# Four graph layers on one core: the third layer's closing batch norm, residual and layer norm moved into the fourth layer

## The chip, the cores and the metric

The kernel runs on one core of a Trainium2 chip. The metric is the device time of one execution in microseconds (us), the median of three runs. The engines are TensorE (PE), VectorE (DVE), ScalarE (ACT), GpSimd (POOL) and SyncE (SP), which here only issues DMAs. Each engine works through its own program in order and waits at semaphores; a DMA is issued by an engine's queue (SPq, ACTq) and is carried out by 16 DMA engines.

## The reference

Eight graphs (batch 8) of N = 1024 nodes with C = 128 features each, `x` of (8, 1024, 128), all float32, share one 1024 x 1024 adjacency. Four layers follow each other, each as `x = layernorm(x + layer(x))` over the 128 features. The third and the fourth are what matters here:

```
# layer 3 (L2 in the code)
agg = A_hat @ x                         # per graph
h   = relu(batchnorm(agg.reshape(-1, d) @ W1.T + b1, g1, be1))   # 256 wide
out = batchnorm(h @ W2.T + b2, g2, be2)                          # 128 wide
x   = layernorm(x + out)
# layer 4 (L3 in the code): masked attention with 4 heads of 32 features
scores = q k^T / sqrt(32) + mask ; attn = softmax ; out = attn v
x   = layernorm(x + out)
```

`batchnorm` takes mean and variance over all 8 x 1024 nodes, so its terms are known only once every graph's product with W2 is there. From then on each graph can be finished by itself: scale and shift each feature, add `x`, layer norm over the features.

## The kernel before

All of `x` lies in SBUF as `keep.x_all`, 1024 columns for each graph (8 tiles of 128 nodes). The program is a sequence of blocks; a block ends when all engines are through with it.

**`layer2_output`** is the last block of the third layer. The hidden values `l2.hT` lie in SBUF with the features on the partitions. Its first half walks over the graphs with `over_graphs`: ACT rectifies two halves of 128 hidden features (`rectify`, L1173), ACT and DVE split them in a high and a low float32r part (L1176, L1215, L1217), PE multiplies by W2, which is split too, with three matmuls of 512 columns for each of two halves of nodes and two of features (L1152, 12 a graph), ACT adds the bias on the way out of PSUM into `oT` (L1185), DVE takes the statistics (L1226). Then come the terms of the batch norm (L1085 to L1093). The second half walks over the eight graphs again: ACT scales and shifts `oT` into `z` (L1194), PE turns it with eight transposes (L1160), DVE adds `x` (L1233) and takes the layer norm's statistics (L123, L127), POOL works out the terms (L174 to L179, one of them a power, L177), ACT normalises eight tiles into `keep.x_all` (L186).

**`layer3`** is the last block. It goes through 32 steps a graph with `walk`: for step `st`, PE turns the exponentials of step `st` (L1438, eight transposes into the two banks of `pE`), forms the scores of step `st + 3` (L1455), and on even steps multiplies four pairs of tiles by the values (L1469). DVE takes the masked row minimum of step `st + 2` (L1576) and empties one bank of `pE` (L1585) in three steps of four; ACT does the exponential of step `st + 1` (L1524) and empties the other bank (L1532, L1536). Every eighth step closes two tiles of nodes (`finish` on DVE at steps 1, 9, 17, 25, `statistics` at 5, 13, 21, 29, then `norm.pool` on POOL and `store` on SP at 6, 14, 22, 30). The next graph's inputs are prepared one graph ahead at the steps in `PREP`, through the one PSUM bank `p_prep`: `x` turned at 10 and 11, keys at 12 and 13, queries at 20 and 21, values at 22 and 23; POOL copies the next graph's `x` to `v_n` at step 8 (`take_x`, L1395).

SP's queue is written out in order by `step` in the block for SP: `store`, then at step 14 sixteen DMAs of keys (`stack_k`), at step 22 sixteen DMAs of half the queries (`stack_q(0)`), at step 31 sixteen more (`stack_q(1)`, L1328). What comes after `stack_q(1)` in SP's program is the next graph's step 0.

Of the kernel before, what the change touches and what calls it, by code (L numbers as in the profile page):

```python
# [188 lines left out]


# [665 lines left out]
def layer2_graph(nc, W1, b1, g1, be1, W2, b2, g2, be2, W_next, keep, l2):  # L856


    with ExitStack() as ctx:
# [4 lines left out]
        wt_f = m.sb("wt_f", [P, 2 * H])  # L864
# [44 lines left out]
        @block.scalar  # L909
        def _(act):  # L910
            for mt in range(NT):
                act.wait_ge(s["tr_done"], mt + 1)
                nc.scalar.activation(keep.a2t[:, mt, :], pt[:, mt % 4, :], ACT.Copy, scale=-1.0,
                                     accum_out=cols[:, mt:mt + 1]).then_inc(s["ev_done"], 1)
            act.wait_ge(s["w_ps"], 1)
            nc.scalar.copy(wt_f[:], pw[:]).then_inc(s["wt_done"], 1)

        @block.vector
        def _(dve):
# [22 lines left out]
            split_weights(nc, dve, ((wt_f[:, 0:H], l2.w1_hi[:], l2.w1_lo[:]), (wt_f[:, H:2 * H], l2.w2_hi[:], l2.w2_lo[:])), s["w_split"])  # L942
# [159 lines left out]
def layer2_output(nc, keep, l2):  # L1102
# [3 lines left out]
    with ExitStack() as ctx:  # L1106
        m = Mem(nc, ctx, "l2o")
        t1 = norm_tiles(m, KH)
        t2 = norm_tiles(Mem(nc, ctx, "l2p"), 1)
        stats2 = m.sb("stats2", [P, NB * HALVES * 6])  # L1110
        r_f = m.sb("r_f", [P, 2, KH, N])
        r_hi, r_lo = m.sb("r_hi", [P, 2, KH, N], F32R), m.sb("r_lo", [P, 2, KH, N], F32R)
        z = r_f[:, :, 0, :]
        y = r_f[:, :, 1, :].rearrange("p g (t c) -> p g t c", c=C)
        norm = RowNormScalar(m, NT)
        ps = [m.ps(f"ps{k}", [P, HALVES, BANK]) for k in range(2)]
        pz = [m.ps(f"pz{k}", [P, HALVES, BANK]) for k in range(2)]
        s = {n: m.sem(n) for n in ("expo_done", "passed", "own1", "var1", "rstd1", "bn1", "own2", "var2", "rstd2", "bn2", "r_done", "r_hi0", "r_hi1",
                                   "r_lo", "o_ps", "o_done", "stats", "z_done", "z_ps", "y_done")}
        oT = l2.hT[:, 0, :]  # L1120
        block = ctx.enter_context(nc.Block())

        @block.gpsimd
        def _(pool):
# [9 lines left out]

            def normalise(at):
                b, par = at(0)
                norm.pool(nc, pool, b, par)

            over_graphs(pool, 0, 0, normalise)
# [4 lines left out]
        @block.tensor  # L1144
        def _(pe):
            def product(at):
                b, par = at(0)
                for n in range(HALVES):
                    for k in range(KH):
                        pe.wait_ge(s["r_lo"], b * KH + k + 1)  # L1150
                        for i, (w, v) in enumerate(((l2.w2_hi, r_hi), (l2.w2_hi, r_lo), (l2.w2_lo, r_hi))):
                            last = nc.tensor.matmul(ps[par][:, n, :], w[:, k * P:(k + 1) * P], v[:, par, k, n * BANK:(n + 1) * BANK],  # L1152
                                                    start=k == 0 and i == 0, stop=k == KH - 1 and i == 2)
                last.then_inc(s["o_ps"], 1)

            def turn(at):
                b, par = at(0)
                pe.wait_ge(s["z_done"], b + 1)
                for t in range(NT):
                    last = nc.tensor.transpose(pz[par][:, t // 4, (t % 4) * P:(t % 4 + 1) * P], z[:, par, t * P:(t + 1) * P], keep.ident[:])  # L1160
                last.then_inc(s["z_ps"], 1)

            over_graphs(pe, 0, 0, product)
            over_graphs(pe, 0, 0, turn)

        @block.scalar
        def _(act):
            def rectify(b, par):

                if not isinstance(b, int) or b >= 2:  # L1170
                    act.wait_ge(s["o_ps"], b - 1)
# [3 lines left out]
                act.wait_ge(s["r_done"], (b + 1) * KH)  # L1175
                nc.scalar.copy(r_hi[:, par, 1], r_f[:, par, 1]).then_inc(s["r_hi1"], 1)  # L1176

            def first(at):
                if ahead := at(1):
                    rectify(*ahead)  # L1180
                if now := at(0):
                    b, par = now
                    act.wait_ge(s["o_ps"], b + 1)
                    act.sem_inc(s["passed"], 1)
                    nc.scalar.activation(oT[:, bass.ds(b * N, N)], flat(ps[par]), ACT.Identity,  # L1185
                                         bias=l2.p2[:, 0:1]).then_inc(s["o_done"], 1)

            def second(at):
                if now := at(0):
                    b, par = now  # L1190
                    if not isinstance(b, int) or b >= 2:
                        act.wait_ge(s["y_done"], b - 1)
                        act.sem_inc(s["passed"], 1)
                    nc.scalar.activation(z[:, par, :], oT[:, bass.ds(b * N, N)], ACT.Identity, bias=t2["shift"][:],  # L1194
                                         scale=t2["scale"][:]).then_inc(s["z_done"], 1)
                if behind := at(-2):
                    b, par = behind
                    norm.scalar(nc, act, y[:, par], keep.x_all[:, bass.ds(b * BC, BC)].rearrange("p (t c) -> p t c", c=C), b, par)

            act.wait_ge(s["bn1"], KH)  # L1200
            over_graphs(act, 1, 0, first)
            act.wait_ge(s["bn2"], 1)
            over_graphs(act, 0, 2, second)

        @block.vector
        def _(dve):
# [12 lines left out]
            def first(at):
                if ahead := at(1):  # L1220
                    split(*ahead)
                if now := at(0):
                    b, par = now
                    dve.wait_ge(s["o_done"], b + 1)
                    for n in range(HALVES):
                        nc.vector.bn_stats(stats2[:, bass.ds((b * HALVES + n) * 6, 6)],  # L1226
                                           oT[:, bass.ds(b * N + n * BANK, BANK)]).then_inc(s["stats"], 1)

            def second(at):
                b, par = at(0)  # L1230
                dve.wait_ge(s["z_ps"], b + 1)
                norm.wait_slot(dve, b)
                nc.vector.tensor_tensor(y[:, par].rearrange("p t c -> p (t c)"), flat(pz[par]), keep.x_all[:, bass.ds(b * BC, BC)], ALU.add)\  # L1233
                    .then_inc(s["y_done"], 1)
                dve.wait_ge(s["y_done"], b + 1)
                norm.vector(nc, dve, y[:, par], b, par)

            over_graphs(dve, 1, 0, first)
            dve.wait_ge(s["stats"], NB * HALVES)
            batch_norm_terms(nc, dve, stats2[:], l2.p2[:, 1:2], l2.p2[:, 2:3], t2, (s["own2"], s["var2"], s["rstd2"]), 0, s["bn2"])  # L1240
            over_graphs(dve, 0, 0, second)


def layer2(nc, W1, b1, g1, be1, W2, b2, g2, be2, W_next, keep):
    H = W1.shape[0]
    with ExitStack() as ctx:
# [6 lines left out]
        l2.w2_hi, l2.w2_lo = m.sb("w2_hi", [P, H], F32R), m.sb("w2_lo", [P, H], F32R)  # L1253
# [9 lines left out]
def layer3(nc, keep, out):  # L1263
# [14 lines left out]
    X, K, V, Q = range(4)  # L1278
    PREP = {10: (X, 0), 11: (X, 1), 12: (K, 0), 13: (K, 1), 20: (Q, 0), 21: (Q, 1), 22: (V, 0), 23: (V, 1)}
# [4 lines left out]
    LOADS = 16 * 4 * NH  # L1284
    with ExitStack() as ctx:
# [6 lines left out]
        v_n = [m.sb(f"v_n{k}", [P, NT, C]) for k in range(2)]  # L1292
        e_s = m.sb("e_s", [P, 4, N])
# [5 lines left out]
        norm = RowNorm(m, 2)  # L1299
        pS = [m.ps(f"pS{k}", [P, HALVES, BANK]) for k in range(2)]  # L1300
# [44 lines left out]
        def _(sp):  # L1345
# [40 lines left out]
        def _(pool):  # L1386
            for name, n in CREDIT.items():
                pool.sem_inc(s[name], n)
            norm.pool_init(nc, pool)

            def take_x(b, par):

                if not isinstance(b, int) or b > 1:
                    pool.wait_ge(s["v_ps"], (b - 1) * PAIRS + CREDIT["v_ps"])
                nc.gpsimd.tensor_copy(v_n[par][:].rearrange("p t c -> p (t c)"), keep.x_all[:, bass.ds(b * BC, BC)]).then_inc(s["x_cur"], 1)  # L1395

            def step(at, st):
                if st == 8 and (later := at(STEPS)):
# [272 lines left out]
```

## Time and profile before

| | us |
|---|---|
| median of 3 runs | 1550.33 |
| lowest and highest | 1548.39, 1551.59 |
| the profiled execution | 1547.39 |
| its span in the trace | 1545.6 |
| busy in it: PE, DVE, ACT, POOL | 1415.1, 1052.1, 926.6, 267.7 |

The rows further down come from the profiled execution. Its time is 1.8 us more than its span and 2.9 us less than the median. A start in a row counts from the span's start. The granted clock of TensorE is given as a share of 2.4 GHz; the two levels are 1.2 and 2.4 GHz, 0.5 and 1.0.

### The profile page before, as it was taken

The page shows a single profiled execution, that of the slowest core. Times are in us where ns is not written, and L with a number is a line of the kernel's source. Part 1 is how long each engine was busy: PE and PEld are TensorE (multiplying, and loading weights), DVE is VectorE, ACT ScalarE, POOL GpSimd, SP SyncE. Part 2 cuts the span into 40 slices and gives each one's busy share as a digit, 9 for nine tenths or more (in the row PEclk, how much of TensorE's full clock was granted, in tenths as well). Part 3 has the DMA queues.
Part 4 walks back from the last instruction along what each step waited for, and adds up shares of the span by engine and source line. Part 5 has one row for each costly group of instructions (what it writes and reads, how often), then busy time and mean ns, then how long its engine had stood idle before and what let it go on. Part 6 is the DMA issues. An engine that isn't in the chain of part 4 may idle for free. (4 is left out here: it accounts for less than half of the span.)

```text
span 1545.6 us, 28123 instructions
## 1 busy us (share of the span) xinstructions
PE 1415.1 (92%) x9396; PEld 1106.4 (72%) x9396; DVE 1052.1 (68%) x2145; ACT 926.6 (60%) x1682; POOL 267.7 (17%) x406
## 2 busy tenths in 40 slices
PE   5999999979999999999499653899999999999997
PEld 3788888858888888888388432666666666666665
DVE  5988888933341242331477774789888898889897
ACT  3666666642141142321423766789888998889896
POOL 1244434310010010100360013011111111111112
PEclk9999999999999999999799875899999999999999
DMA  7000000000000000000000000342332223231310
GB/s 221 1 1 1 0 0 0 0 25 1 1 0 0 0 0 0 0 0 0 13 1 1 0 0 19 91 92 61 81 71 64 63 66 73 53 84 41 89 39 15
DMA packets 39940, 48.98 MB, mean 32 GB/s; under 512 B 8480, under 2 KB 26272, under 8 KB 39840
## 3 DMA queue, kind: packets, MB, share of 16 engines
q1 hardware_dynamic: 39456, 46.89, 12.4%
q8 instruction: 59, 0.97, 0.3%
q10 hardware_dynamic: 384, 0.79, 0.2%
q14 instruction: 41, 0.34, 0.1%
HBM read 9.90 MB, written 4.19 MB: 9 GB/s over the span
## 5 line engine op out<-in xcount | busy, mean ns | idle before, releaser
L1576 DVE CUSTOM_DVE_ANT_0 l_e_s<-l_pS,keep_neg_a 128x1024 f32<-128x1024 f32 x256 | 311.8, 1218 | 30.2 <-PE l_pS L1455 24.5
L1524 ACT ACTIVATE l_e_s<-l_e_s,l_rmin 128x1024 f32<-128x1024 f32 x256 | 296.5, 1158 | 16.2 <-DVE l_rmin L1576 15.7
L1438 PEld LDWEIGHTS l_pE<-keep_ident,l_e_s 128*128 128x128 f32 x2048 | 221.3, 141 | 97.5 <-issue 83.0
L1438 PE MATMUL l_pE<-keep_ident,l_e_s 128*128 128x128 f32 x2048 | 279.5, 279 | 7.8 <-issue 2.3
L679 PE MATMUL l_ps<-graph_a2t,l_n_hi 128*128 128x512 f32 x512 | 201.0, 393 | 4.8 <-DVE l_n_lo L802 4.8
L679 PE MATMUL l_ps<-graph_a2t,l_n_lo 128*128 128x512 f32 x512 | 200.2, 391 | 0.0
L1455 PE MATMUL l_pS<-l_k,l_q 128*128 128x512 f32 x512 | 192.3, 457 | 8.0 <-DMA l_q<-l_lo_s 8.0
L1532 ACT COPY l_et<-l_pE 128x512 f32<-128x512 f32 x256 | 148.8, 581 | 32.5 <-PE l_pE L1438 30.3
L1585 DVE COPY l_et<-l_pE 128x512 f32<-128x512 f32 x192 | 132.0, 688 | 16.0 <-PE l_pE L1438 15.2
L1469 PE MATMUL l_pV<-l_et,l_v_n 128*32 128x256 f32 x2048 | 136.4, 385 | 0.0
L140 POOL TENSOR_TENSOR l_ln_ve<-l_ln_mv,l_ln_consts 128x2 f32<-128x2 f32 x64 | 12.8, 200 | 675.0 <-DVE l_ln_mv L127 675.0
L423 ACT ACTIVATE l_e_s<-l_e_s,l_rmin 128x1024 f32<-128x1024 f32 x64 | 73.8, 1152 | 86.8 <-DVE l_rmin L523 86.6
L372 PE MATMUL l_pV<-l_et,l_h_n 128*128 128x256 f32 x512 | 120.9, 379 | 1.7 <-DVE l_y L537 1.7
L679 PEld LDWEIGHTS l_ps<-graph_a2t,l_n_hi 128*128 128x128 f32 x512 | 96.7, 189 | 24.7 <-issue 5.0
L809 DVE TENSOR_TENSOR l_f_lo<-l_ps,l_f_hi 128x512 fp32r<-128x512 f32 x48 | 32.6, 691 | 116.0 <-ACT l_f_hi L761 116.0
L679 PEld LDWEIGHTS l_ps<-graph_a2t,l_n_lo 128*128 128x128 f32 x512 | 96.8, 189 | 19.8
L372 PEld LDWEIGHTS l_pV<-l_et,l_h_n 128*128 128x128 f32 x512 | 96.8, 190 | 17.0 <-issue 2.1
L1469 PEld LDWEIGHTS l_pV<-l_et,l_v_n 128*32 128x32 f32 x2048 | 53.7, 109 | 61.7 <-issue 38.0
L1455 PEld LDWEIGHTS l_pS<-l_k,l_q 128*128 128x128 f32 x512 | 80.6, 193 | 22.4 <-issue 18.9
L761 ACT ACTIVATE l_f_hi<-l_ps 128x512 fp32r<-128x512 f32 x48 | 27.9, 595 | 107.0 <-PE l_ps L679 106.8
L511 DVE TENSOR_TENSOR l_t_s<-l_pS,keep_neg_a 128x1024 f32<-128x1024 f32 x64 | 78.0, 1219 | 18.0 <-PE l_pS L359 17.8
L523 DVE CUSTOM_DVE_ANT_0 l_e_s<-l_e_s,l_t_s 128x1024 f32<-128x1024 f32 x64 | 78.9, 1233 | 0.2 <-DVE l_e_s L518 0.2
(225 smaller groups left out, 2581.4 us busy)
## 6 DMA issues: line engine op xcount, KB each, us to landing
l_q<-l_hi_s SPq DMA_DIRECT2D x128, 64.0 KB, 2.0
l_q<-l_lo_s SPq DMA_DIRECT2D x124, 64.0 KB, 2.0
l_k<-l_hi_s SPq DMA_DIRECT2D x56, 128.0 KB, 2.4
l_k<-l_lo_s SPq DMA_DIRECT2D x56, 128.0 KB, 2.4
keep_x_all<-in_x SPq DMA_DIRECT2D x8, 512.0 KB, 7.0
l_a_f<-in_adj SPq DMA_DIRECT2D x8, 512.0 KB, 10.4
out_x<-l_y SPq DMA_DIRECT2D x32, 128.0 KB, 1.8
l_k<-l_k SPq DMA_DIRECT2D x12, 128.0 KB, 2.8
```

Of the source, the lines that this page charges most:

```text
L372: last = nc.tensor.matmul(pV[:, 0, :], h_n[par][:, j, :], et[ib % 2][:, j, :], start=j == 0, stop=j == NT - 1)
L423: nc.scalar.activation(e_s[:, st % 4, :], e_s[:, st % 4, :], ACT.Exp, bias=rmin[:, st:st + 1], scale=-1.0, accum_out=rsum[:, st:st + 1]).t ...
L511: nc.vector.tensor_tensor(t_s[:, st % 4, :], pS[st % 2][:].rearrange("p a b -> p (a b)"), keep.neg_a[:, st, :], ALU.mult).then_inc(s["t_do ...
L523: nc.vector.tensor_tensor_reduce(out=e_s[:, st % 4, :], in0=e_s[:, st % 4, :], in1=t_s[:, st % 4, :], scale=1.0, scalar=3e38, op0=ALU.add, ...
L679: last = nc.tensor.matmul(bank(job)[:], v[:, at:at + P], keep.a2t[:, t, n * BANK:(n + 1) * BANK], start=t == 0 and k == 0, stop=t == NT - ...
L1438: last = nc.tensor.transpose(pE[k][:, j * P:(j + 1) * P], e_s[:, st % 4, (4 * k + j) * P:(4 * k + j + 1) * P], keep.ident[:])
L1455: last = nc.tensor.matmul(pS[st % 2][:, k, :], q4[:, h, at:at + P], k4[par][:, h, k * BANK:(k + 1) * BANK], start=True, stop=True)
L1469: last = nc.tensor.matmul(pV[h * HD:(h + 1) * HD, :], v_n[par][:, j, h * HD:(h + 1) * HD], et[ib % 2][:, h, j, :], start=j == 0, stop=j == ...
L1524: nc.scalar.activation(e_s[:, st % 4, :], e_s[:, st % 4, :], ACT.Exp, bias=rmin[:, st:st + 1], scale=-1.0, accum_out=rsum[:, st // 8, st % ...
L1532: nc.scalar.copy(et[ib % 2][:, h, 0:4, i2 * P:(i2 + 1) * P], pE[0][:].rearrange("p (j i) -> p j i", i=P))\
L1576: nc.vector.tensor_tensor_reduce(out=e_s[:, st % 4, :], in0=pS[st % 2][:].rearrange("p a b -> p (a b)"), in1=keep.neg_a[:, 2 * ib + i2, :] ...
L1585: nc.vector.tensor_copy(et[ib % 2][:, h, 4:8, i2 * P:(i2 + 1) * P], pE[1][:].rearrange("p (j i) -> p j i", i=P))\
```

## The change

The third layer's block now closes graph 0 alone. The products `oT` of graphs 1 to 7 are sent to DRAM (`keep.o_spill`, 512 KB each) while the block runs, and the last layer fetches each of them one graph ahead (`load_z` on SP at step 0), scales and shifts it on DVE (`affine`, step 2), turns it on PE (steps 3 and 4, through `p_prep`), adds `x` on DVE (`add_z`, steps 3 and 4), takes statistics on DVE (step 5), works out the terms on POOL (`GraphNorm.pool`, step 5) and normalises on DVE (steps 7 and 8). `take_x` moves from step 8 to step 9 and waits for that. In the product, W2 and the rectified values are no longer split: two float32 matmuls take the place of six float32r ones for each half of the nodes, and DVE, not ACT, takes the product out of PSUM. In `finish` one multiplication of 256 columns takes the place of two of 128.

```diff
+class GraphNorm:
+    def statistics(self, nc, y):
+        for t in range(NT):
+            nc.vector.bn_stats(self.stats[:, t, :], y[:, t * C:(t + 1) * C]).then_inc(self.stats_done, 1)
...
+    def pool(self, nc, pool, n):
...
+        after(self.stats_done, (n + 1) * NT)
+        nc.gpsimd.tensor_tensor(self.sums[:], self.stats[:, :, 1:3], self.stats[:, :, 4:6], ALU.add).then_inc(self.own, 1)
+        nc.gpsimd.tensor_tensor(self.diff[:], self.stats[:, :, 1], self.stats[:, :, 4], ALU.subtract).then_inc(self.own, 1)
+        after(self.own, own + 1)
+        nc.gpsimd.tensor_tensor(self.mv[:], self.sums[:], self.consts[:, 0:2, :].rearrange("p k w -> p w k"), ALU.mult).then_inc(self.own, 1)
+        after(self.own, own + 2)
+        nc.gpsimd.tensor_tensor(self.diff[:], self.diff[:], self.diff[:], ALU.mult).then_inc(self.own, 1)
+        after(self.own, own + 4)
+        nc.gpsimd.tensor_tensor(self.diff[:], self.diff[:], self.consts[:, 2, :], ALU.mult).then_inc(self.own, 1)
+        nc.gpsimd.tensor_tensor(self.rstd[:], var, self.consts[:, 3, :], ALU.add).then_inc(self.own, 1)
+        after(self.own, own + 6)
+        nc.gpsimd.tensor_tensor(self.diff[:], self.diff[:], self.rstd[:], ALU.add).then_inc(self.own, 1)
+        after(self.own, own + 7)
+        nc.gpsimd.tensor_tensor(self.rstd[:], self.diff[:], self.consts[:, 4, :], ALU.pow).then_inc(self.own, 1)
+        after(self.own, own + 8)
+        nc.gpsimd.tensor_tensor(self.shift[:], neg_mean, self.rstd[:], ALU.mult).then_inc(self.terms, 1)
+
+    def vector(self, nc, dve, y, tiles):
+        for t in tiles:
+            nc.vector.tensor_scalar(y[:, t * C:(t + 1) * C], y[:, t * C:(t + 1) * C], self.rstd[:, t:t + 1], self.shift[:, t:t + 1],
+                                    ALU.mult, ALU.add).then_inc(self.normed, 1)
...
 layer2_output, SP and PE:
+            for b in range(1, NB):
+                sp.wait_ge(s["o_done"], b + 1)
+                sp.dma_start(keep.o_spill[b], oT[:, b * N:(b + 1) * N]).then_inc(s["spilled"], 16)
...
-                        pe.wait_ge(s["r_lo"], b * KH + k + 1)
-                        for i, (w, v) in enumerate(((l2.w2_hi, r_hi), (l2.w2_hi, r_lo), (l2.w2_lo, r_hi))):
...
+                        pe.wait_ge(s["r_done"], b * KH + k + 1)
+                        last = nc.tensor.matmul(ps[par][:, n, :], l2.w2[:, k * P:(k + 1) * P], r_f[:, par, k, n * BANK:(n + 1) * BANK],
+                                                start=k == 0, stop=k == KH - 1)
...
 layer2_output, DVE:
+            def evacuate(at):
...
+                dve.wait_ge(s["o_ps"], b + 1)
...
+                nc.vector.tensor_scalar(oT[:, bass.ds(b * N, N)], flat(ps[par]), l2.p2[:, 0:1], None, ALU.add).then_inc(s["o_done"], 1)
...
 layer3:
+    PREP = {3: (Z, 0), 4: (Z, 1), 10: (X, 0), 11: (X, 1), 12: (K, 0), 13: (K, 1), 20: (Q, 0), 21: (Q, 1), 22: (V, 0), 23: (V, 1)}
...
+            def load_z(b, par):
+                if not isinstance(b, int) or b > 1:
+                    sp.wait_ge(s["x_ps"], (b - 1) * NP + BEFORE)
+                    sp.sem_inc(s["passed"], 1)
+                sp.dma_start(z[:], keep.o_spill[bass.ds(b, 1)].rearrange("o p n -> p (o n)")).then_inc(s["z_in"], 16)
...
+                if st == 0 and (later := at(st + STEPS)):
+                    load_z(later[0], later[1])
...
+                if st == 5 and (later := at(st + STEPS)):
+                    graph_norm.pool(nc, pool, later[0] - 1)
+                if st == 9 and (later := at(st + STEPS)):
                     take_x(later[0], later[1])
...
 PE, prepare:
+                if kind == Z and n == 0:
+                    pe.wait_ge(s["z_done"], b)
...
 DVE:
+            def affine(b, par):
+                dve.wait_ge(s["z_in"], 16 * b)
...
+                nc.vector.tensor_scalar(z[:], z[:], keep.o_scale[:], keep.o_shift[:], ALU.mult, ALU.add).then_inc(s["z_done"], 1)
+
+            def add_z(b, par, n):
+                dve.wait_ge(s["x_ps"], b * NP + ORDER.index((Z, n)) + 1)
...
+                x_half = keep.x_all[:, bass.ds(b * BC + n * BANK, BANK)]
+                nc.vector.tensor_tensor(x_half, p_prep[:], x_half, ALU.add).then_inc(s["x_left"], 1)
...
+                    if st == 2:
+                        affine(later[0], later[1])
+                    elif st in PREP and PREP[st][0] == Z:
+                        add_z(later[0], later[1], PREP[st][1])
+                    elif st == 5:
...
+                        graph_norm.statistics(nc, x_g)
+                    elif st in (7, 8):
+                        dve.wait_ge(graph_norm.terms, later[0])
...
+                        graph_norm.vector(nc, dve, x_g, range(4 * (st - 7), 4 * (st - 6)))
```

## Rows read from the trace of the kernel before

**Rows 1.** Windows by stage: each engine's busy time (instructions), granted clock, DMA share, GB/s.
```profile
862.00:907.00 45.00, 29.77 (x96) 20.64 (x96) 35.81 (x45) 35.10 (x32) 0.53 (x2) 0.83 0.00 0
907.00:946.00 39.00, 15.48 (x64) 12.69 (x64) 25.97 (x126) 28.06 (x56) 15.73 (x29) 0.51 0.00 0
...
1117.27:1133.12 15.85, 15.85 (x148) 10.85 (x147) 14.88 (x33) 14.73 (x28) 3.10 (x5) 1.00 0.22 53
```

**Rows 2.** Critical chain, a stretch of the last layer: start, us, what.
```profile
998.11 0.86 PE l_p_prep L1430 x2
...
1119.03 1.02 PE l_pE L1438 x8
```

**Rows 3.** Timeline, start of the last layer, weight loads of a float32 product.
```profile
958.00 0.34 PEld L1430 LDWEIGHTS l_pS<-l_xT,keep_w_qkv 128*128 128x128 f32 x1 [0.52 <-issue]
958.85 0.23 PEld L1430 LDWEIGHTS l_pS<-l_xT,keep_w_qkv 128*128 128x128 f32 x1 [0.52 <-issue]
959.33 0.19 PEld L1430 LDWEIGHTS l_pS<-l_xT,keep_w_qkv 128*128 128x128 f32 x1 [0.24 <-issue]
959.76 0.19 PEld L1430 LDWEIGHTS l_pE<-l_xT,keep_w_qkv 128*128 128x128 f32 x1 [0.24 <-DVE l_k L1568]
```

**Rows 4.** Timeline of the third layer's last block: start, us, engine, line, what.
```profile
862.95 2.37 ACT L1173 ACTIVATE l2o_r_f<-l_hT,l2o_bn_shift,l2o_bn_scale 128x1024 f32<-128x1024 f32 x2 [5.11 <-DVE l2o_bn_shift L1093]
...
904.62 1.29 DVE L1226 BATCH_NORM_STATS2 l2o_stats<-l_hT 128x6 f32<-128x512 f32 x2 [2.47 <-ACT l_hT L1185]
...
907.96 2.37 ACT L1194 ACTIVATE l2o_r_f<-l_hT,l2p_bn_shift,l2p_bn_scale 128x1024 f32<-128x1024 f32 x2 [3.37 <-DVE l2p_bn_shift L1093]
...
911.26 1.23 DVE L1233 TENSOR_TENSOR l2o_r_f<-l2o_pz,keep_x_all 128x1024 f32<-128x1024 f32 x1 [3.34 <-PE l2o_pz L1160]
912.52 1.65 DVE L123 BATCH_NORM_STATS2 l2o_ln_stats<-l2o_r_f 128x6 f32<-128x128 f32 x8
...
913.99 1.97 PE L1160 MATMUL l2o_pz<-keep_ident,l2o_r_f 128*128 128x128 f32 x8 [1.06 <-ACT l2o_r_f L1194]
...
914.95 0.21 POOL L175 TENSOR_TENSOR l2o_ln_neg_mean<-l2o_ln_zeros,l2o_ln_mv 128x8 f32<-128x8 f32 x1
915.23 1.65 POOL L177 TENSOR_TENSOR l2o_ln_rstd<-l2o_ln_ve,l2o_ln_consts 128x8 f32<-128x8 f32 x1
...
950.24 3.18 ACT L186 ACTIVATE keep_x_all<-l2o_r_f,l2o_ln_shift,l2o_ln_rstd 128x128 f32<-128x128 f32 x8 [0.62 <-POOL l2o_ln_shift L179]
```

**Rows 5.** SP's queue: the second half of the queries, graphs 0, 2 and 5.
```profile
982.92 5.03 SPq L1328 DMA_DIRECT2D l_q<-l_lo_s  x8
...
1111.79 5.91 SPq L1328 DMA_DIRECT2D l_q<-l_hi_s  x8
1117.74 5.04 SPq L1328 DMA_DIRECT2D l_q<-l_lo_s  x8
...
1331.76 5.02 SPq L1328 DMA_DIRECT2D l_q<-l_lo_s  x8
```

**Rows 6.** Landing of DMAs: groups by tile, and the loads of x.
```profile
l_k<-l_hi_s SPq DMA_DIRECT2D x56, 128.0 KB, 2.4
...
DMA to landing us min/median/max: 4.2/7.0/13.5
```

**Rows 7.** DVE's timeline: end of step 2, graphs 0, 2, 5; step 9, graph 2.
```profile
981.03 0.69 DVE L1585 COPY l_et<-l_pE 128x512 f32<-128x512 f32 x1
...
1118.42 0.69 DVE L1585 COPY l_et<-l_pE 128x512 f32<-128x512 f32 x1
1119.02 1.21 DVE L1576 CUSTOM_DVE_ANT_0 l_e_s<-l_pS,keep_neg_a 128x1024 f32<-128x1024 f32 x1
...
1130.37 1.21 DVE L1576 CUSTOM_DVE_ANT_0 l_e_s<-l_pS,keep_neg_a 128x1024 f32<-128x1024 f32 x1
...
1336.58 1.21 DVE L1576 CUSTOM_DVE_ANT_0 l_e_s<-l_pS,keep_neg_a 128x1024 f32<-128x1024 f32 x1
```

**Rows 8.** One line's durations (min/median/max ns): a scale and shift in SBUF.
```profile
L518 DVE TENSOR_SCALAR l_e_s<-l_t_s x64: 681/691/2858, 21.4 to 305.3; 128x1024 f32<-128x1024 f32 x64
```

More of the change, by code:

```diff
@@ L1147, in product, with rectify @@
                 b, par = at(0)
+                if not isinstance(b, int) or b >= 2:
+                    pe.wait_ge(s["o_done"], b - 1)
                 for n in range(HALVES):
                     for k in range(KH):
-                        pe.wait_ge(s["r_lo"], b * KH + k + 1)
-                        for i, (w, v) in enumerate(((l2.w2_hi, r_hi), (l2.w2_hi, r_lo), (l2.w2_lo, r_hi))):
-                            last = nc.tensor.matmul(ps[par][:, n, :], w[:, k * P:(k + 1) * P], v[:, par, k, n * BANK:(n + 1) * BANK],
-                                                    start=k == 0 and i == 0, stop=k == KH - 1 and i == 2)
+                        pe.wait_ge(s["r_done"], b * KH + k + 1)
+                        last = nc.tensor.matmul(ps[par][:, n, :], l2.w2[:, k * P:(k + 1) * P], r_f[:, par, k, n * BANK:(n + 1) * BANK],
+                                                start=k == 0, stop=k == KH - 1)
                 last.then_inc(s["o_ps"], 1)
[L1156 to L1161, printed above, removed]
             over_graphs(pe, 0, 0, product)
-            over_graphs(pe, 0, 0, turn)
+            pe.wait_ge(s["z_done"], 1)
+            for t in range(NT):
+                last = nc.tensor.transpose(pz[:, t // 4, (t % 4) * P:(t % 4 + 1) * P], z[:, t * P:(t + 1) * P], keep.ident[:])
+            last.then_inc(s["z_ps"], 1)
         @block.scalar
         def _(act):
-            def rectify(b, par):
+            def rectify(at):
+                b, par = at(0)
                 if not isinstance(b, int) or b >= 2:
@@ L1174, in rectify @@
                                          bias=t1["shift"][:, k:k + 1], scale=t1["scale"][:, k:k + 1]).then_inc(s["r_done"], 1)
[L1175 to L1198, printed above, removed]
             act.wait_ge(s["bn1"], KH)
-            over_graphs(act, 1, 0, first)
+            over_graphs(act, 0, 0, rectify)
             act.wait_ge(s["bn2"], 1)
-            over_graphs(act, 0, 2, second)
+            nc.scalar.activation(z[:], oT[:, 0:N], ACT.Identity, bias=keep.o_shift[:], scale=keep.o_scale[:]).then_inc(s["z_done"], 1)
+            act.wait_ge(norm.terms, 1)
+            norm.scalar(nc, act, x_0, range(0, 3))
         @block.vector
@@ L1219, in first @@
[L1219 to L1229, printed above, removed]
-                b, par = at(0)
[L1231 to L1236, printed above, removed]
@@ L1238, in _ @@
-            over_graphs(dve, 1, 0, first)
+            def evacuate(at):
+                b, par = at(0)
+                dve.wait_ge(s["o_ps"], b + 1)
+                dve.sem_inc(s["passed"], 1)
+                nc.vector.tensor_scalar(oT[:, bass.ds(b * N, N)], flat(ps[par]), l2.p2[:, 0:1], None, ALU.add).then_inc(s["o_done"], 1)
+                dve.wait_ge(s["o_done"], b + 1)
+                for n in range(HALVES):
+                    nc.vector.bn_stats(stats2[:, bass.ds((b * HALVES + n) * 6, 6)],
+                                       oT[:, bass.ds(b * N + n * BANK, BANK)]).then_inc(s["stats"], 1)
@@ L1239, in _ @@
+            over_graphs(dve, 0, 0, evacuate)
             dve.wait_ge(s["stats"], NB * HALVES)
             batch_norm_terms(nc, dve, stats2[:], l2.p2[:, 1:2], l2.p2[:, 2:3], t2, (s["own2"], s["var2"], s["rstd2"]), 0, s["bn2"])
-            over_graphs(dve, 0, 0, second)
+            dve.wait_ge(s["z_ps"], 1)
+            nc.vector.tensor_tensor(x_0, flat(pz), x_0, ALU.add).then_inc(s["y_done"], 1)
+            dve.wait_ge(s["y_done"], 1)
+            norm.statistics(nc, x_0)
+            dve.wait_ge(norm.terms, 1)
@@ L1244, in layer2 @@
+            norm.vector(nc, dve, x_0, range(3, NT))
 def layer2(nc, W1, b1, g1, be1, W2, b2, g2, be2, W_next, keep):
@@ L1284, in layer3 @@
     LOADS = 16 * 4 * NH
+    BEFORE = sum(kind == Z for kind, _ in ORDER)
     with ExitStack() as ctx:
@@ L1420, in prepare @@
                     pe.wait_ge(s["turned_left"], turned)
-                if kind == X:
+                if kind == Z:
+                    for t in range(4):
+                        at = (4 * n + t) * P
+                        last = nc.tensor.transpose(pX[:, t * P:(t + 1) * P], z[:, at:at + P], keep.ident[:])
+                elif kind == X:
                     for t in range(4):
@@ L1477, in turn_out @@
                     pe.wait_ge(s["turned_left"], b * PAIRS + ib)
-                last_graph = isinstance(b, int) and b == NB - 1
-                done(pe, "x_left", (b + 1) * NP + (0 if last_graph else sum(st < 8 * ib + 16 for st in PREP)))
+                left = NB - 1 - b if isinstance(b, int) else NB
+                later = range(0, min(left, 2) * STEPS, STEPS)
+                done(pe, "x_left", (b + 1) * NP + sum(first + st < 8 * ib + 16 for first in later for st in PREP))
                 for i2 in range(2):
@@ L1550, in step @@
                     copy_sum(behind[0], behind[1], behind[2] // 8)
-                if st in PREP and (later := at(st + STEPS)):
+                if st in PREP and PREP[st][0] != Z and (later := at(st + STEPS)):
                     prepare(later[0], later[1], *PREP[st])
-            for kind, n in ORDER:
+            for kind, n in ORDER[BEFORE:]:
                 prepare(0, 0, kind, n)
```

121 lines of the change are left out of this document (75 added, 46 removed).

## The prediction

> **What bounds the kernel now.** I read the windows by stage first [rows 1]. Two stages matter. The third layer's last block runs from 862 to 953.4 us, where its last normalisation ends (950.24 + 3.18, [rows 4]). In its first half no engine is full: in 45 us ACT is busy for 35.1, DVE for 35.8, PE for 29.8. In the second PE has 15.5 of 39 us at a granted clock of 0.51, and ACT, DVE and POOL pass each graph round between them. There is time to be had here. The last layer is different: in the sixteen microseconds that eight steps take, PE is busy for all 15.85 at clock 1.00 and DVE for 14.88 [rows 1]. What is put into it is paid for, on PE in full, on DVE beyond about 1 us for eight steps. Then I looked at SP's queue and at when DVE passes each step [rows 5, 7], because the change puts a transfer between the two.
>
> **Third layer's block, first half.** A float32 matmul of 512 columns shows as two records, together 0.86 us at full clock [rows 2]; at its start the last layer loads float32 weights every 0.85 us, and every 0.43 us once the clock is up, so the low level costs twice as much [rows 3]. Four such matmuls a graph are 3.44 us, and eight graphs 27.5. PE starts when the first rectified half is there, 862.95 + 1.2 = 864.2 [rows 4]. It has then been idle, so I take 4.5 us at the low level, as at the last layer's start, where PE begins at about 954.3 and the loads quicken at 959 [rows 3]; that costs 2.25 us. ACT's two rectifications take 2.37 us a graph [rows 4], and DVE's way out of PSUM (nearest row: the addition from PSUM, 1.23) with two statistics (1.29) takes 2.6 [rows 4]; both lie beside PE's 3.44. So PE, never starved, ends at 864.2 + 27.5 + 2.3 = 894.0. Add 1.3 for the last evacuation and 1.35 for its statistics: 896.6 (before: 904.62 + 1.29 = 905.9, [rows 4]). The spills are 512 KB each 3.44 us on an idle DMA [rows 1], and the last has 14 us to land before the block ends: nothing.
>
> **Second half, graph 0 alone.** Terms 2.05 (905.9 to 907.96), scale and shift 1.2, eight transposes at the low clock 2.0, addition 1.25, statistics 1.65 [rows 4]: 896.6 + 8.2 = 904.8. POOL's chain has eight small operations and a power: the power 1.65, the others about 0.28 from start to start where they wait for each other, as from 914.95 to 915.23 [rows 4], say 4.2 with the hand-over. Three tiles on ACT at 0.4 (3.18 for eight, [rows 4]) add 1.4: 910.4. The block is 953.4 - 910.4 = **43.0 us** shorter. Bounds: 39 (the small POOL operations and the evacuation half as dear again) to 45. Leaving W2 unsplit takes four DVE instructions out of an earlier block and adds one ACT copy: 0 to 1 us, taken as 0.
>
> **Last layer: when z arrives.** `load_z` stands in SP's program behind `stack_q(1)`, sixteen DMAs that take SP 0.62 to 0.74 us each to issue. In graph 2 they run from 1111.79 to 1122.78 [rows 5], and nothing lets `load_z` overtake them. DVE is at the place where `affine` will stand at 1119.02, when the evacuation of step 2 is through [rows 7]. So `load_z` is not even issued when DVE asks for its result. From issue to landing, 128 KB take 2.4 us, and the fastest 512 KB of x took 4.2 [rows 6]; I take 4.0, bounds 3.1 and 5.5 (z's rows are 4 KB, x's 512 bytes). With 0.3 for the wait and registers, z lands at 1122.78 + 4.3 = 1127.1, and DVE has stood for 8.1 us. Behind it in DVE's queue are the row minima, for which ACT waits; PE itself waits for `z_done` in its step 3, ahead of the next scores. All three stop.
>
> The same sum: in graph 0 SP is through at 982.92 + 5.03 = 987.95, z lands at 992.3, and DVE asks at 979.9 (12.4 us); in graph 5 it is 1336.78, 1341.1 and 1336.58 (4.5 us), the shortest [rows 5, 7]. The other four, read the same way, give 7.1, 5.5, 8.4 and 8.6. Seven stalls, **54.6 us**; at 3.1 and 5.5 for the landing 48 and 65.
>
> The Trainium skill ("DMA: Bandwidth & Descriptors", "Anatomy of one DMA") gives 2.0 us and bytes over 436 GB/s for a DMA, though for one issued by GpSimd: an estimate of 3.2 us for 512 KB, by which the stalls would sum to 49. The same page ("Issuing engines are not separate DMA queues") calls the sequencer's time to start a DMA usually small beside the DMA; here sixteen of them outweigh the transfer that waits behind them.
>
> **Last layer: the work added.** For each of graphs 1 to 7, DVE gets `affine` at 0.69 [rows 8], two additions from PSUM of 512 columns (half of 1.23, [rows 4]), eight statistics at 1.65 [rows 4], eight tiles to scale and shift (1.4; below by 0.69 for all columns, above by 3), and at step 7 a wait for POOL: terms come 4.2 us after the statistics, DVE fills 3.5 of it with two steps, 0.7 is left. That is 5.7. PE gets eight transposes, 1.02 [rows 2]. From 1119.02 to step 9 at 1130.37 DVE needs 11.35 us before [rows 7], with under 1 us idle, so about 5 us more after. At that point PE has used DVE's lateness to run ahead into the preparation steps, where it is the bound: it is further on by about one step's turn, scores and values (2.5 us of work, which comes back). I take 2.7 a graph for six graphs and 3.5 in graph 0, where no values are multiplied yet: **20 us**; bounds 7 (PE's transposes alone) and 38.
>
> **Clock.** A PE that stops for 5 to 12 us comes back slower: at the last layer's start the loads are at twice their interval [rows 3]. In that time it loses some 2 us of work, mostly under DVE's backlog: 0.5 a graph, **3.5 us**, bounds 0 and 14. The Trainium skill ("TensorE: Matmul & The Clock Gate", "HAM oscillation") says that waits for DMAs in a loop throttle the clock anew each time and cost half of the throttled time; charged in full it would be the upper bound here.
>
> **finish.** One multiplication instead of two, 32 times, at most 0.2 us each on an engine that is not the bound there: -1. `take_x` one step later waits for step 8's tiles and ends 1.1 us later, when PE is still in step 10's transposes: 0. The first copy, prologue and drain are otherwise as before: 0.2 for the new credits and constants, taken as 0.
>
> **Sum.** -43.0 + 54.6 + 20 + 3.5 - 1 = +34 on the profiled 1547.4 is 1581.5; the median is 2.9 above that execution, so **1584**.
>
> **Rivals.** (1) The z load comes in time, because SP starts the queries earlier than I read it or DVE arrives later; then nothing stands in for the 43 us but 20: 1550.3 - 43 + 20 - 1 = 1526. For it: the transfers themselves leave the DMA engines at 0.22 of their time [rows 1]. Against: the order in SP's program and seven times out of seven its clock. It would come out faster than before only if the mean stall were under 3 us instead of 7.8, that is if the issue were 5 us earlier. Chance 0.12. (2) DVE's backlog is not given back and POOL's chain is longer, as POOL also has the layer norm of two tiles behind it in the same step: 5.7 instead of 2.7 a graph, +20: 1604. Chance 0.12. (3) The float32 product does not hold the clock (0.83 in the stage before, [rows 1]) and runs at the low level: 55 us in place of 30, +25: 1609. Against: PE has no gap in it. Chance 0.05. (4) The forecast: 0.71.
>
> **Numbers.** The likeliest case's own range goes from 1563 (48 + 10 - 43 - 2) to 1613 (65 + 30 + 8 - 40), both on 1550.3. With the edges of its neighbours I give 1554 to 1617; rival 1 and mishaps stay out. 0.2% (3 us) is what a measurement here can tell from no change. Faster 0.13, within 0.2% 0.01, slower 0.86.
>
> **What would show it.** The block's end at about 910 us with PE without gaps in the product, two records of 0.43 each; in the last layer a wait of DVE's `affine` for the z load, 4 to 12 us, seven times, with `load_z` issued right behind L1328's sixteen and PE and ACT idle at the same place; a granted clock under 1.00 after it; DVE full from there to step 9. It is wrong if z's wait is under 3 us, or if the block ends after 915.

## The result and the profile after

| | before | changed |
|---|---|---|
| median, us | 1550.62 (4 runs) | 1602.89 (4 runs) |
| lowest, highest | 1548.39, 1551.59 | 1599.86, 1604.49 |
| span of the profiled execution | 1545.6 | 1601.1 |

The ratio is 1.0337, 95% interval 1.0318 to 1.0356: 52 us slower, where 34 were forecast. That lies inside the stated range of 1554 to 1617 us, but 19 us above the stated 1584.

**The third layer's block.** Timeline of the changed kernel: start, us, engine, line.

```profile
864.35 4.63 ACT L1232 ACTIVATE l2o_r_f<-l_hT,l2o_bn_shift,l2o_bn_scale 128x1024 f32<-128x1024 f32 x4 [5.11 <-DVE l2o_bn_shift L1152]
...
865.64 29.20 PE L1214 MATMUL l2o_ps<-l2o_r_f,l_w 128*128 128x512 f32 x64 [7.22 <-ACT l2o_r_f L1232]
...
896.53 1.29 DVE L1255 BATCH_NORM_STATS2 l2o_stats<-l_hT  x2 [0.15 <-DVE l_hT L1252]
...
901.17 1.97 PE L1221 MATMUL l2o_pz<-keep_ident,l2o_z 128*128 128x128 f32 x8 [6.33 <-ACT l2o_z L1238]
...
906.26 0.21 POOL L222 TENSOR_TENSOR l2o_gn_sums<-l2o_gn_stats 128x16 f32<-128x16 f32 x1 [7.00 <-DVE l2o_gn_stats L205]
...
909.98 0.20 POOL L236 TENSOR_TENSOR l2o_gn_shift<-l2o_gn_mv,l2o_gn_rstd 128x8 f32<-128x8 f32 x1 [0.18 <-POOL l2o_gn_rstd L234]
910.21 1.37 DVE L240 TENSOR_SCALAR keep_x_all<-keep_x_all,l2o_gn_rstd,l2o_gn_shift 128x128 f32<-128x128 f32 x5 [4.13 <-POOL l2o_gn_shift L236]
```

PE goes through its 32 matmuls (64 records) in one piece of 29.2 us, without a gap. From the first rectification to the last tile the block takes 911.6 - 864.35 = 47.2 us; before it was 953.4 - 862.95 = 90.5 [rows 4]. It is 43.2 us shorter. It starts 1.4 us later, and 1.0 of that is there already at 755 us, in stages that nobody touched.

**The last layer.** It now takes 688.3 us from its first transpose to the end against 591.3, 97 more. First the seven fetches of z, then one of them. The lines of z's tile (min/median/max ns, first and last start), what they waited for, and how long a load takes:

```profile
L1391 SPq DMA_DIRECT2D l_z<-o_spill x7: 362/366/582, 946.8 to 1452.8; - x7
L1628 DVE TENSOR_SCALAR l_z<-l_z,keep_o_scale,keep_o_shift x7: 811/814/814, 950.4 to 1456.4; 128x1024 f32<-128x1024 f32 x7
...
  DMA l_z<-o_spill: 52.7, 7
...
  DVE l_z L1628: 52.7, 7
  PE l_p_prep L1472: 52.1, 7
...
DMA to landing us min/median/max: 3.2/3.4/3.5
```

SP's queue in graph 2 of the changed kernel:

```profile
1101.63 5.92 SPq L1356 DMA_DIRECT2D l_q<-l_hi_s  x8
1107.59 5.02 SPq L1356 DMA_DIRECT2D l_q<-l_lo_s  x8
1112.97 0.37 SPq L1391 DMA_DIRECT2D l_z<-o_spill  x1
```

And the same graph on DVE, from the end of step 2 to step 9:

```profile
1107.84 0.69 DVE L1650 COPY l_et<-l_pE 128x512 f32<-128x512 f32 x1
1116.50 0.81 DVE L1628 TENSOR_SCALAR l_z<-l_z,keep_o_scale,keep_o_shift 128x1024 f32<-128x1024 f32 x1 [7.98 <-DMA l_z<-o_spill]
1117.23 1.22 DVE L1641 CUSTOM_DVE_ANT_0 l_e_s<-l_pS,keep_neg_a 128x1024 f32<-128x1024 f32 x1
...
1118.97 0.68 DVE L1634 TENSOR_TENSOR keep_x_all<-l_p_prep,keep_x_all 128x512 f32 x1
...
1124.56 1.65 DVE L205 BATCH_NORM_STATS2 l_gn_stats<-keep_x_all 128x6 f32 x8
...
1130.45 1.43 DVE L240 TENSOR_SCALAR keep_x_all<-keep_x_all,l_gn_rstd,l_gn_shift  x4 [0.77 <-POOL l_gn_shift L236]
...
1133.55 1.10 DVE L240 TENSOR_SCALAR keep_x_all<-keep_x_all,l_gn_rstd,l_gn_shift  x4
1134.57 1.22 DVE L1641 CUSTOM_DVE_ANT_0 l_e_s<-l_pS,keep_neg_a 128x1024 f32<-128x1024 f32 x1
```

The z load is issued right behind the sixteenth load of the queries, 4.5 us after DVE is ready for it (1112.97 against 1107.84 + 0.69 = 1108.5), and lands 3.5 us later. The seven waits are 12.8, 6.3, 8.0, 4.9, 7.9, 4.8 and 8.0 us. ACT and PE stand with DVE. From `affine` to step 9 (1116.50 to 1134.57) 18.1 us pass, where 11.35 passed from the same place before (1119.02 to 1130.37, [rows 7]): 6.7 us more of work and waiting, behind the wait for z.

What PE did in that stretch is the part that the prediction had otherwise. PE's timeline, graph 2, steps 8 to 10:

```profile
1132.02 0.66 PE L1490 MATMUL l_pE<-keep_ident,l_e_s 128*128 128x128 f32 x4
1133.69 0.66 PE L1490 MATMUL l_pE<-keep_ident,l_e_s 128*128 128x128 f32 x4 [1.01 <-DVE l_et L1650]
1134.10 0.71 PE L1507 MATMUL l_pS<-l_k,l_q 128*128 128x512 f32 x2
1134.92 1.06 PE L1490 MATMUL l_pE<-keep_ident,l_e_s 128*128 128x128 f32 x8
1136.91 0.63 PE L1475 MATMUL l_p_prep<-keep_ident,l_v_n 128*128 128x128 f32 x4 [0.93 <-DVE l_y L1664]
```

PE stops in the middle of a step's eight transposes, for the bank of `pE` that DVE has not emptied yet (L1650), and again ahead of turning x, for `p_prep`, which DVE's `finish` still holds (L1664). Over the last layer the two waits come to this (sum, count, longest):

```profile
PE l_pE L1490 <- DVE l_et L1650: 9.0, 14, 1.0
...
PE l_p_prep L1475 <- DVE l_y L1664: 5.7, 6, 1.0
```

In the kernel before PE waits 0.4 us for the bank, once, and never for `finish`.

Windows of the same graph: the wait, and the stretch behind it (columns as in [rows 1]).

```profile
1107.80:1116.50 8.70, 1.74 (x24) 1.00 (x15) 0.72 (x3) 1.91 (x4) 0.00 (x0) 0.88 0.44 129
1116.50:1134.60 18.10, 15.59 (x120) 11.00 (x120) 16.89 (x41) 10.89 (x20) 5.22 (x13) 0.87 0.03 9
```

The clock is at 0.88 and 0.87, where the stretch before the change had 1.00 [rows 1]. In the same stretch behind the other six waits it is 0.81 to 0.87. Over the whole last layer it is 0.94 against 0.98; here are the kernel before and then the changed one:

```profile
954.30:1545.60 591.30, 565.33 (x4928) 389.04 (x4928) 501.86 (x1024) 505.59 (x928) 73.58 (x137) 0.98 0.28 65
...
912.80:1601.10 688.30, 595.22 (x4984) 409.72 (x4984) 542.32 (x1125) 508.19 (x928) 96.04 (x205) 0.94 0.25 62
```

### The profile page after: what moved, and what is told of

The parts are those of the page before. It is cut to its first block and busy times, and to the rows that moved or that the text cites. A ratio compares the mean times of both kernels' runs of the same rounds, so it can differ in the third digit from the quotient of the medians.

```text
span 1601.1 us, 28002 instructions
## 1 busy us (share of the span) xinstructions
PE 1431.3 (89%) x9364; PEld 1108.5 (69%) x9364; DVE 1055.2 (66%) x2106; ACT 881.2 (55%) x1599; POOL 276.3 (17%) x453
## 5 line engine op out<-in xcount | busy, mean ns | idle before, releaser
L1490 PEld LDWEIGHTS l_pE<-keep_ident,l_e_s 128*128 128x128 f32 x2048 | 227.9, 144 | 111.9 <-issue 83.2
L1490 PE MATMUL l_pE<-keep_ident,l_e_s 128*128 128x128 f32 x2048 | 288.6, 284 | 17.4 <-DVE l_et L1650 9.0
L1507 PE MATMUL l_pS<-l_k,l_q 128*128 128x512 f32 x512 | 197.8, 469 | 7.6 <-DMA l_q<-l_lo_s 7.6
L1585 ACT COPY l_et<-l_pE 128x512 f32<-128x512 f32 x256 | 148.4, 580 | 42.2 <-PE l_pE L1490 40.5
L1650 DVE COPY l_et<-l_pE 128x512 f32<-128x512 f32 x192 | 132.0, 688 | 14.0 <-PE l_pE L1490 13.2
L140 POOL TENSOR_TENSOR l_ln_ve<-l_ln_mv,l_ln_consts 128x2 f32<-128x2 f32 x64 | 12.8, 201 | 525.7 <-DVE l_ln_mv L127 525.7
```

The costliest lines, as they stand in the source:

```text
L1490: last = nc.tensor.transpose(pE[k][:, j * P:(j + 1) * P], e_s[:, st % 4, (4 * k + j) * P:(4 * k + j + 1) * P], keep.ident[:])
L1507: last = nc.tensor.matmul(pS[st % 2][:, k, :], q4[:, h, at:at + P], k4[par][:, h, k * BANK:(k + 1) * BANK], start=True, stop=True)
L1585: nc.scalar.copy(et[ib % 2][:, h, 0:4, i2 * P:(i2 + 1) * P], pE[0][:].rearrange("p (j i) -> p j i", i=P))\
L1650: nc.vector.tensor_copy(et[ib % 2][:, h, 4:8, i2 * P:(i2 + 1) * P], pE[1][:].rearrange("p (j i) -> p j i", i=P))\
```

## The experiments

Medians are given with the ratio to the kernel before, run on the same chip; its medians there were 1548.1 (e1 to e4), 1549.1 (e5 to e8), 1549.4 (e9, e10) and 1548.2 (e11, e12).

**e1: the z load ahead of the queries.**

```diff
-                if st == 0 and (later := at(st + STEPS)):
-                    load_z(later[0], later[1])
+                if st == 0:
+                    if later := at(st + STEPS):
+                        load_z(later[0], later[1])
+                    if at(-1):
+                        done(sp, "s_ps", at(0)[0] * STEPS)
+                    stack_q(1)
...
-                if st == STEPS - 1 and (later := at(st + STEPS)):
-                    done(sp, "s_ps", later[0] * STEPS)
-                    stack_q(1)
-            stack_q(1)
             walk(sp, STEPS, 0, 15, step)
```

> The changed kernel with one order turned round in SP's program: the z load is issued ahead of the sixteen DMAs of the second half of the queries (in graph 0 too), and these follow it at step 0. Everything else is as changed. If the seven waits for z (52.7 us in the trace) are paid in full, z is there in time in six graphs and about 2 us late in graph 0, and the kernel takes 1603 - 50 = 1553 us. If the waits only take up time that the added work would lose anyway, it stays near 1600. If SP's queue is the limit and the queries are now late, PE waits for q at step 16 and it lands between.

Measured: 1545.4 us, 0.9985 (0.9975 to 0.9995). In its list of waits one wait for z is left, in graph 0:

```profile
DVE l_z L1628 <- DMA l_z<-o_spill: 2.2, 1, 2.2
```

The ratio falls by 0.0352, or 54.5 us. Of these 50.5 are the waits (52.7 - 2.2). The other 4 fit the clock. Here are e1's whole last layer, then DVE from `affine` to step 9 in graph 2 and the window of that stretch:

```profile
912.80:1541.70 628.90, 580.86 (x4984) 396.10 (x4982) 539.70 (x1125) 507.95 (x928) 96.19 (x203) 0.98 0.27 68
...
1088.29 0.80 DVE L1628 TENSOR_SCALAR l_z<-l_z,keep_o_scale,keep_o_shift 128x1024 f32<-128x1024 f32 x1
...
1105.71 1.21 DVE L1641 CUSTOM_DVE_ANT_0 l_e_s<-l_pS,keep_neg_a 128x1024 f32<-128x1024 f32 x1
...
1088.29:1105.70 17.41, 15.23 (x132) 10.24 (x128) 16.58 (x41) 12.04 (x23) 5.24 (x13) 1.00 0.16 43
```

With z in time this stretch runs at clock 1.00 and takes 17.4 us, where the changed kernel took 18.1 at 0.87. At 0.65 us a graph that makes 4.6 us in seven, an estimate from one graph. No run changes the clock by itself.

PE's two waits for DVE stay in e1, and the one for the bank grows:

```profile
PE l_pE L1490 <- DVE l_et L1650: 14.1, 14, 1.0
...
PE l_p_prep L1475 <- DVE l_y L1664: 5.7, 6, 1.0
```

**e2: the block alone.** The Z entries of `PREP`, `load_z`, `affine`, `add_z`, the statistics, the terms and the normalising tiles are left out of the last layer, and `take_x` is back at step 8. The spills to DRAM stay.

> The changed third-layer block and finish, with all that was added to the last layer left out (no z load, no scale and shift, no transposes of z, no additions, no layer norm of graphs 1 to 7, so these graphs enter the last layer without the third layer's result). It prices the block alone: 1550.6 - 43 (block) - 1 (finish) = 1506 us, plus up to 1.5 for the start of the block, which came 1.4 us later in the changed kernel. Rival: the shorter block costs something later (clock, a colder start of the last layer), then 1515 or more.

Measured: 1505.6 us, 0.9723 (0.9707 to 0.9739). The block with `finish` is worth 42.9 us, where 44 were worked out. Nothing of it is lost later: the last layer takes 589 us against 591 in the kernel before. Neither of PE's two waits for DVE is in its list. The work added to the last layer, without the late z, therefore costs what lies between e2 and e1: 1545.4 - 1505.6 = 39.9 us, 2.2 of them the first z. The prediction had 20. In e1's list 22 us of this are PE waiting for DVE (14.1, 5.7 and 2.4 for z).

**e3: e1 without the layer norm of graphs 1 to 7.**

```diff
-                    elif st == 5:
...
-                        graph_norm.statistics(nc, x_g)
-                    elif st in (7, 8):
-                        dve.wait_ge(graph_norm.terms, later[0])
...
-                        graph_norm.vector(nc, dve, x_g, range(4 * (st - 7), 4 * (st - 6)))
...
-                if st == 5 and (later := at(st + STEPS)):
-                    graph_norm.pool(nc, pool, later[0] - 1)
```

> e1 with the layer norm of graphs 1 to 7 left out (no statistics, no terms on POOL, no normalising tiles; z load, scale and shift, transposes and additions stay). If DVE's added work is paid in full, it is 1.65 + 2.1 + 0.77 of wait = 4.5 us a graph less than e1, 31 in seven: about 1522 us. If DVE's lateness is given back in the steps where PE is the bound, as the prediction had it (2.5 us a graph), only some 14 us less than e1: 1539.

Measured: 1524.1 us, 0.9840 (0.9823 to 0.9856): 21.4 us less than e1, 3.1 a graph, between the two expected gains (31 and 14; the times of 1522 and 1539 were counted from the 1553 expected of e1). Of 4.5 us on DVE two thirds are paid for. PE's wait for the bank falls from 14.1 to 2.6 us and the one for `finish` is gone, 17.2 us together.

**e10: only PE's transposes left.** e3 with `affine` left out and each addition cut to one column.

> e3 with DVE's share cut further: the scale and shift of z is left out, and the two additions take one column each instead of 512, so that of all the added work only PE's eight transposes a graph (and the load) are left. If DVE's time is paid for, about 1.7 us a graph come off e3 (1524): 1512, and what stays above e2 (1505.6) is PE's 7 us. If PE's transposes and their place are what costs, it stays at 1520 or more.

Measured: 1516.8 us, 0.9785 (0.9769 to 0.9801): 8.5 us less than e3 by the ratios, 1.2 a graph of 1.7, and 9.6 above e2, where PE's eight transposes are 7.1 in seven graphs. PE's wait for the bank is down to 0.5 us. Its trace has PE waiting 2.88 us for the first z, which makes up the difference:

```profile
941.44 1.12 PE L1470 MATMUL l_p_prep<-keep_ident,l_z 128*128 128x128 f32 x4 [2.88 <-DMA l_z<-o_spill]
```

So the 40 us are, by the steps from e1 to e3 to e10 to e2: 21 to 22 for the layer norm, 8.5 for scale, shift and additions, 7 for PE and 2 to 3 for the first z.

**e5: the z load from ACT's queue, SP's order left alone.** `load_z` issues from ACT, in ACT's step 0.

```diff
+                if st == 0 and (later := at(st + STEPS)):
+                    load_z(later[0], later[1])
```

> The changed kernel with the z load issued from ACT's queue at ACT's step 0, and SP's order of the queries left as the change has it. If it was the place in SP's queue that made z late, this is as good as e1 but for 0.6 us of issuing on ACT a graph: 1546 to 1550 us, with a late z in graph 0 alone. If e1 gained by moving the queries and not by the early z, it stays near 1600.

Measured: 1543.7 us, 0.9968 (0.9955 to 0.9981), and no wait for the z load in its list at all. The queries are where the change put them, so e1 gained by the z load alone. The graph 0 wait that was expected did not come: ACT is at its step 0 early enough.

**e6, e7, e8: DVE's work handed to POOL.** In e6 POOL scales and shifts z; e8 is e1 with POOL normalising four of eight tiles by a multiplication and an addition; e7 has both.

```diff
+                nc.gpsimd.tensor_scalar(z[:], z[:], keep.o_scale[:], keep.o_shift[:], ALU.mult, ALU.add).then_inc(s["z_done"], 1)
...
+                    nc.gpsimd.tensor_tensor(part, part, graph_norm.rstd[:, 4:8, None].broadcast_to([P, 4, C]), ALU.mult)
...
+                    nc.gpsimd.tensor_tensor(part, part, graph_norm.shift[:, 4:8, None].broadcast_to([P, 4, C]), ALU.add)
```

> e1 with the scale and shift of z done by POOL instead of DVE, as soon as z has landed. z is there about 3.5 us before DVE's step 2 and PE wants it 1 us later. If DVE's time is what is paid for, 0.73 us a graph come off: 1540 us. If POOL takes longer than some 4.5 us for 1024 columns, PE waits for it and the kernel is slower than e1.

> e6, and POOL normalises four of the eight tiles right behind its terms (a multiplication and an addition of 512 columns, about 1.2 us each), DVE the other four at step 8; step 7's work and its wait for the terms (0.77) leave DVE. If DVE's time is paid in full 1.8 us a graph come off e6: 1528 us. If part is given back anyway: 1533. Rival: POOL's copy of x for the values comes 1.4 us later and PE waits for it at step 10: no gain over e6.

> e1 with POOL normalising four of the eight tiles as in e7, and the scale and shift left on DVE. 1.8 us a graph off e1 if DVE's time is paid in full (1533 us), 1538 if part is given back; no gain if PE then waits for the copy of x.

Measured: e6 1542.9 us, 0.9965 (0.9951 to 0.9978); e7 1543.1, 0.9961 (0.9947 to 0.9976); e8 1545.7, 0.9980 (0.9967 to 0.9993). e6's 0.9965 against e1's 0.9985 would be some 3 us of the 5 expected, but their intervals overlap, so a gain is not shown. e7 and e8 gained nothing: the rival that was named for them held. In e7 PE waits for POOL's copy of x in all seven graphs (12.5 us in e8, and no such wait in e1):

```profile
PE l_p_prep L1491 <- POOL l_v_n L1439: 12.3, 7, 2.1
```

**e9: the whole layer norm but its statistics on POOL.** `add_z` leaves x + z in z's tile; POOL scales and shifts the tiles from there into `v_n`, at once, and copies them to `x_all`; DVE's steps 7 and 8 are free. z's tile is needed for longer, so `load_z` waits for the normalised tiles of the graph before.

> e6 with the whole layer norm but its statistics taken off DVE: the sum of x and z stays in z's tile, POOL scales and shifts its eight tiles into v_n right behind the terms (about 0.2 to 0.3 us a tile) and copies them to x_all, ahead of the layer norm of the two output tiles in the same step. DVE loses 2.1 us of work and 0.77 of waiting a graph. If DVE's time is what is paid for, 14 to 20 us come off e6: 1523 to 1529. If POOL's chain is now what PE waits for at step 10, as in e7, it stays at 1540 or more.

Measured: 1536.7 us, 0.9906 (0.9889 to 0.9923): 9 us below e6 by the ratios, not 14 to 20. The tiles took POOL 0.47 us each where 0.2 to 0.3 were expected, and PE still waits 7.8 us in seven graphs for the copy. A line of POOL's timeline of e9:

```profile
1029.34 3.74 POOL L1439 TENSOR_SCALAR l_v_n<-l_z,l_gn_rstd,l_gn_shift 128x128 f32<-128x128 f32 x8 [0.21 <-POOL l_gn_shift L236]
```

And one of its list of waits (sum, count, longest):

```profile
PE l_p_prep L1484 <- POOL keep_x_all L1443: 7.8, 7, 1.6
```

**e4 and e12: the float32 product alone**, put into the kernel before (the product, W2 unsplit, DVE's evacuation and statistics; the last layer untouched). e12 is the same kernel again beside e11.

> The kernel before with one part of the change alone: the float32 product, W2 unsplit, and DVE taking the product out of PSUM and its statistics; all eight graphs are still finished in the third layer's block, the last layer is as before. From the trace of the changed kernel the first half of the block (first rectification to end of statistics) takes 33.5 us against 43.0: 1550.6 - 9.5 = 1541 us. Rival: the later start of the block by 1.4 us belongs to this part, then 1542.5.

> e4 once more, on the same chip as e11, for the comparison of the two: 0.9926 of the kernel before, 1538 us. If e11 is the better version it is 3 to 5 us below this one; if they agree within 0.2%, the whole move of the layer norm is worth no more than the float32 product alone.

Measured: e4 1537.6 us, 0.9926 (0.9909 to 0.9942); e12 1537.6, 0.9929 (0.9917 to 0.9941). About 11 us, a little more than the 9.5 read from the trace; where the rest comes from is open.

**e11: e9 with the first z load earlier**, between the two groups of first key and query loads.

```diff
             load_first(sp, (0, 1), (0, 1))
+            load_z(1, 1)
             load_first(sp, (2, 3), range(4))
```

> e9 with the first z load issued between the two groups of first key and query loads of the last layer instead of behind them and in front of the second half of the queries. In e9 PE waits 3.6 us for the first z. If that is all, about 3 us come off e9: 1533 to 1534 us. Rival: 0.6 us of issuing and 512 KB ahead of loads that the last layer's start waits for (5.7 us there already) cost as much or more: 1537 or above.

Measured: 1532.6 us, 0.9898 (0.9882 to 0.9913). By the ratios it is 1.2 us below e9 (0.9906), and the intervals overlap, so the gain of 3 us that was expected over e9 is not shown. PE's 3.6 us of waiting for the first z are gone, but it now waits a second time for the first queries, which e9 does not. That is the rival's cost, though the time stays under its 1537:

```profile
932.83 1.19 PE L1517 MATMUL l_pS<-l_k,l_q 128*128 128x512 f32 x2 [3.14 <-DMA l_q<-l_lo_s]
```

e11 has the lowest ratio, 15.6 us below the kernel before and 5.1 below e12 on the same chip; the intervals of these two ratios don't meet, while e9's and e12's do.

## Why the prediction was right, and where it was not

*The block.* -43.0 predicted, -43.2 in the trace and -42.9 in e2 with `finish`. Product 29.75 us predicted, 29.2 in the trace. POOL's chain ended 3.9 us after its first operation's start (906.26 to 910.18) for 4.2.

*The stalls.* 54.6 us predicted, 52.7 in the trace, 12.8 in graph 0, 8.0 in graph 2 and 4.8 in graph 5 (12.4, 8.1 and 4.5). The first of these uses the end of step 2 in graph 0, 979.29 + 0.69 = 979.9; the first line of [rows 7] is the evacuation of step 3. This is the right one:

```profile
979.29 0.69 DVE L1585 COPY l_et<-l_pE 128x512 f32<-128x512 f32 x1
```

The landing took 3.4 us in place of 4.0. The Trainium skill's estimate ("DMA: Bandwidth & Descriptors", "Anatomy of one DMA"), 3.2 us, was nearer to the landing, and its sum of 49 further from the waits. e1 and e5 take the waits away in two ways and get 54 and 57 us back by the ratios. This is the cause of the sign: with z in time the same kernel is 2 (e1) and 5 us (e5) faster than the kernel before, with intervals that leave out 1.

*The clock.* 3.5 us predicted; 4 us are left between e1's gain and the waits that it removed, with a granted clock of 0.81 to 0.87 behind each of the seven stalls. This agrees with the rule of "TensorE: Matmul & The Clock Gate" ("HAM oscillation") in the Trainium skill that a wait for a DMA in a loop throttles the clock anew each time. Its full charge, half of the throttled time, does not show in the time. For the same 4984 records PE is busy for 595.2 us in the changed kernel and for 580.9 in e1, 14 us more, and about 4 were paid. That DVE's backlog lay over the rest is argued from its 16.9 busy us of 18.1 in graph 2.

*The work added, the term that failed.* 20 us predicted, 38 measured (39.9 between e2 and e1, less 2.2 for the first z). The prediction had DVE's share a little too low: 5.7 us a graph with 0.7 of waiting, where the trace has 542.3 - 501.9 = 40.5 us more work in seven graphs, 5.8 each, and 5.4 of waits for the terms, 0.8 each. The eight tiles on DVE took 1.43 + 1.10 = 2.5 us in graph 2, for 1.4. From `affine` to step 9 e1 takes 17.4 us for 11.35 before, 6.1 more, for "about 5". The larger miss is the step "PE has used DVE's lateness to run ahead ... 2.5 us of work, which comes back". Of the 6.1 us, 5.4 a graph were paid (38 in seven), so only about 0.7 came back. PE was stopped before it could get that far ahead. Half of a step's transposes go into a bank that DVE empties in three steps of four, and the next preparation goes through `p_prep`, which DVE's `finish` holds. PE waits for the two 19.8 us in e1 and not at all in e2. e3 and e10 show it from the other side: taking DVE's work out gives back two thirds of it and more, 3.1 of 4.5 and 1.2 of 1.7 us a graph, not the 45% (14 of 31 us) that the prediction's reasoning gave for e3, and the waits go with it.

*Rival 2*, with a chance of 0.12, said that the backlog is not given back and that POOL's chain is longer, and put the time at 1604; 1602.9 was measured. Its first half is the case that came, on top of the forecast's stall. Its second half, POOL as a limit, did not show in the changed kernel, where step 7 waited 0.8 us as forecast. So the sign and the main cause were forecast, and the figure was nearer to this rival's.

The sum by measured terms is -42.9 + 52.7 + 38 + 4 = +52, and +52 was measured. It must close, since 38 and 4 are differences between these same runs; what stands by itself are the 52.7 of waits in the trace and the 42.9 of e2. The 38 were measured with z in time. In the changed kernel the wait for the bank is 9.0 and not 14.1 us, so the 4 us are the clock's price less what the stall may have hidden of the added work.

*Rival 1* (z in time, faster) did not come in the changed kernel. e1 makes its condition, and the sign is as it said, but its price has the same wrong term: 1526 forecast, 1545 in e1. *Rival 3* did not come: the product's granted clock is 0.93 over the stage, its slow first 3 us (865.6 to 868.9) included.

## What to carry to other kernels

A transfer's lead is not the number of steps between its place in the program and its use, but what is issued ahead of it on the same queue: read the queue's rows between the two, at 0.6 us for each issue here. When work is moved into a stage where one engine is full and the next is at 94%, start from the full charge of both (here 38 of 53 us were paid: 40.5 of work and 5.4 of waiting on DVE, 7.1 on PE), and look for the buffers (here one PSUM bank of two and a shared preparation bank) that tie the full engine to the other one before counting on much to be given back. A move that frees 43 us in one stage can still be right: it took the early z load and POOL for the layer norm to keep 5 us more of it than the float32 product alone gave.

## What was not expected of the hardware

POOL did a scale and shift with two scalars for each partition over 128x1024 float32 in 1.2 us (e6: 8.6 us in seven), but eight of 128x128 in 3.74, 0.47 each. A multiplication or an addition of 512 columns with a broadcast operand took it 1.04 to 1.06 (e7). For short tiles on POOL the count mattered more than the columns.
